# Two units of an LSTM stage on one core: unit 1 moved to one whole slot behind unit 0

### What is the reference?

```python
def lstm_last(Wih, Whh, bih, bhh, xs):            # xs: windows of p tokens
    def step(carry, x_t):
        h, c = carry
        g = x_t @ Wih.T + h @ Whh.T + (bih + bhh)
        i, f, gg, o = jnp.split(g, 4, axis=-1)
        c = sigmoid(f) * c + sigmoid(i) * tanh(gg)
        h = sigmoid(o) * tanh(c)
        return (h, c), None
...
x = layernorm(x + L0_gnn(x, W, adj))              # masked attention, 4 heads
h = relu(einsum('ts,bsh->bth', adj, x @ Wg0 + bg0))
h = relu(einsum('ts,bsh->bth', adj, h @ Wg1 + bg1))
for p in range(1, 5):                             # four LSTMs, p steps each
    nw = 128 // p
    wins = h[:, :nw * p, :].reshape(B * nw, p, 128)
    last = lstm_last(Wih[p - 1], Whh[p - 1], bih[p - 1], bhh[p - 1], wins)
    h = h.at[:, jnp.arange(nw) * p + (p - 1), :].set(last.reshape(B, nw, 128))
return layernorm(x + h)                           # x: (64, 128, 128) f32
```

### What does the change do?

A generator, turns, gives the order of slots for TensorE, ScalarE and VectorE alike: unit 0's slot k, then unit 1's slot k-1; unit 1's slot 10 of a pair stands behind unit 0's slot 0 of the next pair, and after the last pair in the tail. In the first pair unit 1 begins with its slot 1, behind unit 0's slot 2. Input products are issued ahead of their turn for unit 1's slot 3 alone (HOISTED; before, for unit 0's slots 5 and 8). VectorE makes the lo part of h at the end of each slot (before, unit 1's slots 3, 4, 6 and 7 made it behind the next cell of unit 0: LATE_LO). Unit 1's output activations stand in its slots 5 to 8 (before 6 to 9). The diff, cut to its core:

```diff
--- before.py
+++ after.py
@@ -969,9 +969,18 @@
                     nc.vector.tensor_tensor(lo, h32, hi.bitcast(F32), ALU.subtract).then_inc(split_ready[c], 1)
 
             n_pairs = units // 2
-            EARLY = 4
-            LATE_LO = (4, 5, 7, 8)
-            NORM_SLOTS = (6, 7, 8, 9)
+            HOISTED = (1, 3)
+            NORM_SLOTS = ((6, 7, 8, 9), (5, 6, 7, 8))
+
+            def turns(i, with_previous):
+
+                for step in range(n_slots):
+                    if with_previous or step > 0:
+                        yield 0, i, step
+                    if step == 0 and with_previous:
+                        yield 1, i - 1, n_slots - 1
+                    elif step > 1 or (step == 1 and with_previous):
+                        yield 1, i, step - 1
 
             def pairs(eng, body, tail):
 
@@ -994,7 +1003,7 @@
                     if k == 0 and with_previous:
                         pe.wait_ge(gate_ready[c], i * n_gates)
 
-                    hoisted = c == 0 and s == 1 and k > EARLY
+                    hoisted = (c, k) == HOISTED
 
                     def bank_free(gate):
                         last = gate_user(k, gate)
@@ -1080,22 +1089,26 @@
                                                  h_all[c][:, :, half * GB + b], ident[:])
                     mm.then_inc(rows_mm[c], 1)
 
+                def slot(c, i, k, with_previous):
+
+                    if slots[k][1] > 0 and (c, k) != HOISTED:
+                        products(c, i, k, with_previous, "inputs")
+                    products(c, i, k, with_previous, "rest")
+                    if (c, k + 1) == HOISTED:
+                        products(c, i, k + 1, with_previous, "inputs")
+
                 def body(i, with_previous):
-                    for k in range(n_slots):
-                        if k == 2 and not with_previous:
+                    for c, pair, k in turns(i, with_previous):
+                        if not with_previous and (c, k) == (0, 1):
+                            continue
+                        if not with_previous and (c, k) == (0, 2):
                             pe.wait_ge(h2_added, groups)
-                        for c in range(2):
-
-                            if slots[k][1] > 0 and not (c == 0 and slots[k][1] == 1 and k > EARLY):
-                                products(c, i, k, with_previous, "inputs")
-                            if with_previous or (k > 0 and (k, c) != (1, 0)):
-                                products(c, i, k, with_previous, "rest")
-                            if c == 0 and k >= EARLY and slots[k][1] == 0:
-                                products(0, i, k + 1, with_previous, "inputs")
-                            if with_previous and k < 2:
-                                rows(c, i, k, GATE_F)
+                        slot(c, pair, k, with_previous)
+                        if with_previous and k < 2:
+                            rows(c, pair, k, GATE_F)
 
                 def tail(i):
+                    slot(1, i - 1, n_slots - 1, True)
                     for c in range(2):
                         rows(c, i, 0, GATE_F)
                         rows(c, i, 1, GATE_I)
@@ -1111,29 +1124,33 @@
                                                    bias=unit_nmr[c][:, b:b + 1], scale=unit_rstd[c][:, b:b + 1])
                     return ins
 
+                def slot(c, i, k):
+
+                    for m in range(len(slot_gates(slots[k][1]))):
+                        step_gate(act, c, i, k, m)
+                    step_tanh(act, c, i, k)
+
                 def body(i, with_previous):
-                    for k, slot in enumerate(slots):
-                        if k == 2 and not with_previous:
+                    for c, pair, k in turns(i, with_previous):
+                        if not with_previous and (c, k) == (0, 1):
+                            step_tanh(act, c, pair, k)
+                            continue
+                        if not with_previous and (c, k) == (0, 2):
                             phase1_over(act)
-                        for c in range(2):
-                            if not with_previous and k == 0:
-                                continue
-                            if with_previous or (k, c) != (1, 0):
-                                for m in range(len(slot_gates(slot[1]))):
-                                    step_gate(act, c, i, k, m)
-                            step_tanh(act, c, i, k)
-                            if with_previous and k in NORM_SLOTS:
-                                n = NORM_SLOTS.index(k)
-                                if n == 0:
-                                    act.wait_ge(shift2_ready[c], i)
-                                ins = normalized(c, range(2 * n, 2 * n + 2))
-                                if k == NORM_SLOTS[-1]:
-                                    ins.then_inc(out_ready[c], 1)
+                        slot(c, pair, k)
+                        if with_previous and k in NORM_SLOTS[c]:
+                            n = NORM_SLOTS[c].index(k)
+                            if n == 0:
+                                act.wait_ge(shift2_ready[c], pair)
+                            ins = normalized(c, range(2 * n, 2 * n + 2))
+                            if k == NORM_SLOTS[c][-1]:
+                                ins.then_inc(out_ready[c], 1)
                     if with_previous:
                         for c in range(2):
                             act.wait_ge(out_sent[c], i * 16)
 
                 def tail(i):
+                    slot(1, i - 1, n_slots - 1)
                     for c in range(2):
                         for half in range(2):
                             act.wait_ge(shift2_ready[c], i + half)
@@ -1163,37 +1180,33 @@
                     ins.then_inc(moments2_ready[c], 1)
 
                 def body(i, with_previous):
-                    for k in range(n_slots):
-                        if k == 2 and not with_previous:
+                    for c, pair, k in turns(i, with_previous):
+                        if not with_previous and (c, k) == (0, 2):
                             phase1_over(dve)
-                        for c in range(2):
-                            if not with_previous and k == 0:
-                                continue
-                            step_cell(dve, c, i, k)
-                            if c == 0 and k in LATE_LO:
-                                step_lo(dve, 1, i, k - 1)
-
-                            if with_previous:
-                                if k < 2:
-                                    residual(c, i, k, GATE_F)
-                                elif k < 4:
-                                    statistics(c, i, k - 2)
-                                elif k == 4:
-                                    moments(c, i * 2, range(UB))
-                            step_h(dve, c, i, k)
-                            if not (c == 1 and k + 1 in LATE_LO):
-                                step_lo(dve, c, i, k)
+                        step_cell(dve, c, pair, k)
+                        if with_previous:
+                            if k < 2:
+                                residual(c, pair, k, GATE_F)
+                            elif k < 4:
+                                statistics(c, pair, k - 2)
+                            elif k == 4:
+                                moments(c, pair * 2, range(UB))
+                        step_h(dve, c, pair, k)
+                        step_lo(dve, c, pair, k)
                     if with_previous:
                         for c in range(2):
                             dve.wait_ge(out_ready[c], i)
 
                 def tail(i):
 
+                    step_cell(dve, 1, i - 1, n_slots - 1)
                     halves = [(c, half) for c in range(2) for half in range(2)]
                     for n in range(len(halves) + 2):
                         if n < len(halves):
                             c, half = halves[n]
                             residual(c, i, half, (GATE_F, GATE_I)[half])
+                        if n == 0:
+                            step_h(dve, 1, i - 1, n_slots - 1)
                         if n > 1:
                             c, half = halves[n - 2]
                             moments(c, i * 2 - 1 + half, range(half * GB, (half + 1) * GB))
```

### What does the profiler show before the change?

How to read it: one execution, slowest core, us unless ns; L and a number is a source line. 1 busy time by engine, 2 the same in 40 slices (tenths; PEclk the granted TensorE clock), 3 DMA queues, 4 the chain that set the end, 5 groups by cost and what they waited for, 6 DMA issues and landing times.

```text
span 508.5 us, 10858 instructions
## 1 busy us (share of the span) xinstructions
PE 458.2 (90%) x3629; PEld 381.4 (75%) x3644; DVE 416.4 (82%) x1015; ACT 374.3 (74%) x764; POOL 122.6 (24%) x171
## 2 busy tenths in 40 slices
PE   6788999999999979979989999899999899999881
PEld 3566788887878766657989588887779895889870
DVE  3889999999999987467777899777998577997675
ACT  1466788888888897766667867788766888666874
POOL 2755454444544322110000204000204002021004
PEclk9899999999999999999999999999999899999895
DMA  5502211121112110100000000002000010000022
GB/s 151 178 11 92 77 64 63 64 64 63 62 62 76 68 45 28 37 0 0 2 1 1 1 1 2 0 1 84 0 0 0 0 49 34 0 0 0 0 82 84
DMA packets 10834, 19.66 MB, mean 39 GB/s; under 512 B 1584, under 2 KB 2480, under 8 KB 10800
## 3 DMA queue, kind: packets, MB, share of 16 engines
q1 hardware_dynamic: 8496, 15.03, 8.9%
q10 hardware_dynamic: 2304, 4.20, 2.2%
HBM read 10.83 MB, written 4.19 MB: 30 GB/s over the span
## 4 chain that ended last, share of the span: by engine, by line
PE 44%; DVE 22%; ACT 22%; issue 9%; ACTq 1%; POOL 1%; DMA 1%; DVEq 0%; SPq 0%; POOLq 0%
PE psum L1011 12%; PE psum L1013 8%; ACT k_or_gates L918 8%; PE psum L284 3%; DVE sc L635 3%; ACT out_sb L1110 3%; PE psum L344 3%; PE psum L351 3%; DVE fc L939 3%; PE psum L302 3%; ACT pr L462 2%; DVE cell L942 2%; ACT tanh_c L925 2%; PE psum L278 2%; PE psum L328 2%
## 5 line engine op out<-in xcount | busy, mean ns | idle before, releaser
L918 ACT ACTIVATE k_or_gates<-psum,b_lstm 128x256 f32<-128x256 f32 (+2 forms) x312 | 151.9, 560 | 22.6 <-PE psum L1013 13.3
L1011 PE MATMUL psum<-h_split,w_hi 128*128 128x256 f32 (+2 forms) x576 | 142.3, 313 | 13.8 <-ACT k_or_gates L918 10.5
L1011 PEld LDWEIGHTS psum<-h_split,w_hi 128*128 128x128 f32 x576 | 101.2, 193 | 19.5 <-ACT k_or_gates L918 12.5
L1013 PE MATMUL psum<-h_step_split,w_hi 128*128 128x256 f32 (+2 forms) x384 | 93.5, 315 | 4.0 <-DVE h_step_split L969 3.7
L1011 PE MATMUL psum<-h_split,w_lo 128*128 128x256 f32 (+2 forms) x288 | 87.6, 310 | 0.0
L925 ACT ACTIVATE tanh_c<-cell 128x512 f32<-128x512 f32 (+2 forms) x88 | 45.2, 514 | 50.7 <-DVE cell L942 33.5
L1013 PEld LDWEIGHTS psum<-h_step_split,w_hi 128*128 128x128 f32 x384 | 65.7, 189 | 9.6 <-DVE h_step_split L969 4.9
L1013 PE MATMUL psum<-h_step_split,w_lo 128*128 128x256 f32 (+2 forms) x192 | 58.5, 311 | 0.0
L1011 PEld LDWEIGHTS psum<-h_split,w_lo 128*128 128x128 f32 x288 | 55.7, 193 | 1.5 <-issue 0.2
L462 ACT ACTIVATE pr<-sc 128x512 f32<-128x512 f32 x64 | 38.8, 640 | 18.4 <-DVE sc L635 18.4
L1232 POOL TENSOR_TENSOR h_split<-h_all,h_split 128x512 fp32r<-128x512 f32 x8 | 13.0, 1629 | 162.9 <-DVE h_split L961 162.9
(11 more groups left out here) (92 smaller groups left out, 843.3 us busy)
## 6 DMA issues: line engine op xcount, KB each, us to landing
xt<-x_cols SPq DMA_DIRECT2D x16, 256.0 KB, 2.9
xr<-x_rows SPq DMA_DIRECT2D x16, 256.0 KB, 2.7
x_rows<-x ACTq DMA_DIRECT2D x16, 256.0 KB, 3.2
out<-out_sb SPq DMA_DIRECT2D x6, 512.0 KB, 2.6
out<-out_sb SPq DMA_DIRECT2D x4, 256.0 KB, 2.0
w_raw<-w_ih SPq DMA_DIRECT2D x3, 256.0 KB, 3.4
w_raw<-w_hh SPq DMA_DIRECT2D x3, 256.0 KB, 3.8
w_in<-w_ih SPq DMA_DIRECT2D x1, 256.0 KB, 4.4
```

What stands on the lines that cost most here:

```text
L918: nc.scalar.activation(gates[c][:, gate, 0:n], psum[:, BANK[c][gate], 0:n], ACT.Tanh if gate == GATE_G else ACT.Sigmoid, bias=b_lstm[:, p ...
L1011: return nc.tensor.matmul(shaped(bank, slot)[:, batches], weights, h_view(h_split[c][:, x_part], slot)[:, batches], **flags)
L1013: return nc.tensor.matmul(bank, weights, h_step_split[c][:, x_part, 0:n], **flags)
```

### How fast was the old version?

| what | before |
|---|---|
| time, median of 3 runs | 508.96 us (508.83 to 509.68) |
| the profiled execution | 510.42 us, span 508.5 us |
| TensorE matmul busy | 458.2 us (90% of the span) |
| VectorE busy | 416.4 us (82%) |
| ScalarE busy | 374.3 us (74%) |
| GpSimd busy | 122.6 us (24%) |
| granted TensorE clock, mean | 0.977 of full speed |
| chain that ended last | PE 44%, DVE 22%, ACT 22%, issue 9% |

### Faster or slower?

The edit cost 0.82% of the run time.

The changed kernel takes 512.98 us (median of 6 runs, 512.56 to 514.34) where the kernel before takes 508.92 us (6 runs): a ratio of 1.0082, 95% interval 1.0068 to 1.0097. It is slower by about 4.1 us. The profiled executions are 512.61 us after and 510.42 us before; the one of before lies 1.5 us above its median, with two stretches of 3.4 us at the lower TensorE clock, so the two traces show less of the difference than the medians do.

What follows compares the result with a forecast made beforehand. The prediction took no engine to be full for long in the LSTM stage, with TensorE running dry where both units open an LSTM. It summed 509 - 9 + 3 = 503 us, 8 times in 10 between 496 and 511.

Steps and rivals of the forecast that it cites:

- That TensorE runs dry where both units open an LSTM, and that the lag takes these waits away: LSTM stage, step 0 of both units: waits on gate activations (10.5 us) and new h (3.7 us) should mostly go.
- That 9 of the 14.2 us come back: LSTM stage: of TensorE's 14.2 us of waits at step 0, 9 us were to shorten the kernel.
- What the change drops: Dropped parts in the LSTM stage: no term in the sum; only the other side had late low parts' loss delaying cells.
- That in the four-step LSTM the chain runs through ScalarE and VectorE, and the order within a slot stays: Four-step LSTM: chain includes output activations; ScalarE's 32.3 us of waits on the cell stay, so not all gain arrives.
- That start and end cost 1.5 us each: First pair: unit 1's second half-slot behind unit 0's next slot, 1.5 us; end: unit 1's last slot alone, 1.5 us.
- The strongest way to the other side: LSTM stage: ScalarE and VectorE pace it, idle time moves, cells delayed, start and end 4 to 5 us: 513; slower 0.20.

### Why was the prediction wrong?

The prediction was 503 us, between 496 and 511, faster at 0.73. Measured: 512.98 us, slower by 0.8%.

**The main cause.** The lag leaves a pair of units as long as it was, 70.84 us before and 70.81 after, and puts unit 1 one slot further behind: it ends 7.18 us after unit 0 in place of 2.47. These 4.7 us at the end are the loss; the medians differ by 4.1 us. The slot that is added there is the one that was taken from the start of the stage, where it had cost nothing: in the first pair unit 1's slot 1 had run while unit 0 waited for its own chain. With it moved away, unit 0's next slot came only 0.32 us earlier, and TensorE stood for 5.55 us.

**That TensorE runs dry where both units open an LSTM, and that the lag takes these waits away.** This step failed first. The two waits that the prediction added up to 14.2 us did go: those on the gate activations fell from 10.5 to 1.2 us, and those on the low part of h, 3.7 us, are no longer listed. But TensorE's waits on the high part of h rose from 3.3 to 16.0 us, so from 210 to 490 us it waited 17.2 us in all where it had waited 18.3; over two pairs in the middle 6.5 us where it had been 8.1. With the early input products and the late low parts alone taken from the kernel before, and its order kept, the same two waits went as well, and TensorE waited 19.3 us for the high part of h. They were the form that its waiting took with those two parts; dropping the parts gave it another, and of these 19.3 us the lag left 16.0.

**That 9 of the 14.2 us come back.** This step failed with it: none came back. What TensorE waits for lies mostly in slack: with a third of its products in slots 3 to 10 left out the kernel before took 505.0 us, 0.9% less, and a pair 69.92 us. Over two pairs of the change ScalarE's waits on TensorE fell by 7.5 us, and its waits on VectorE's cell rose by 8.0. VectorE is no single limit either: with the low parts of h cut down to a few elements the kernel before took 506.2 us, 0.6% less. In the last LSTM, in slots with output activations, ScalarE's own list takes 3.22 us from tanh to tanh in both kernels, without a wait for TensorE.

**What the change drops** stood at nothing in the sum. Without the early input products and the late low parts, and with its order kept, the kernel before took 516.7 us, 7.2 us more. At the full clock a pair without them is under 0.4 us longer; most of the rest lies in stretches at the lower TensorE clock, six in that trace where the kernel before has two. The lag had to make this good before it could win anything.

**That in the four-step LSTM the chain runs through ScalarE and VectorE, and the order within a slot stays.** Right, and it held for more of the stage than was granted. The output activation that the prediction cites for it, at 324.27 us, still belongs to the third step of LSTM 3, but the same chain has others in LSTM 4 (0.77 us at 330.46 us). After the change the chain from 280 to 355 us has less of TensorE in its three lines of products, 29.8% against 42.9%, and ScalarE still waits for the cell of the very slot that it works on, 0.59 us each time in the later steps of the last LSTM.

**That start and end cost 1.5 us each.** Mis-sized: nothing at the start, 4.7 us at the end. The prediction priced the products of unit 1's slot that were put back, but a slot is what all three engines do for it, and alone it runs at the pace of its own chain: 4.72 us from tanh to tanh, against 2.46 to 3.23 us when the other unit shares the turn in the last LSTM. Taking the lag back in the last pair alone gave 512.76 us: unit 1 then ended close behind unit 0, but unit 0 lost the time in which unit 1 caught up. The last pair took 72.74 us with the slot alone at its end and 71.36 us with the slot squeezed in, where a pair without it takes 68.27 us.

**The strongest way to the other side** was given as 513 us: ScalarE and VectorE pace nearly all of the stage, TensorE's idle time only moves, the dropped late low parts delay each next cell, start and end cost 4 to 5 us. That is near enough the 512.98 us measured, but in part by luck. Two of its terms were seen: the idle time moved, and the end cost 4.7 us. The others were not shown: VectorE lightened gave 0.6%, ScalarE was never lightened, and the late low parts were not tried alone in the kernel before; put back into the change, they made it 520.4 us. How the 7.2 us of the two dropped parts divide between them stays open, and so does how the loss with the late low parts under the lag divides between 10.5 us of waits of TensorE on them and two more stretches at the lower clock. No run separates what the lower clock at the start of the changed kernel took from it; the estimate is 0.8 us.

### What carries over to other kernels?

Before crediting the waits of one engine, ask what the tuned kernel already does about them, and add up all waits of that engine before and after: a wait that goes may come back under another name. Whether the waits are worth anything is shown by a run in which that engine has less to do. A lag between two interleaved streams is a debt of one piece of work; it pays only if the middle gets faster by more than that piece costs alone at the end, here 4.5 us against nothing won in four pairs. Two remedies for the same stall need not add up, and here they worked against each other.

### What did the runs show of the hardware?

Two things were not expected. At the start of the stage TensorE stood without work from 217.24 to 222.79 us, and from 219.2 us the granted clock was the lower one, 1.2 GHz, for 6.8 us (windows of the changed kernel; the clock is the third number from the end):

```profile
219.20:226.00 6.80, 3.21 (x11) 2.69 (x12) 3.47 (x6) 1.86 (x4) 1.65 (x1) 0.50 0.00 0
```

In that stretch products of 256 columns came 0.21 us apart, where they come 0.12 us apart at 2.4 GHz. For the nine products of unit 0's slot that fell into it that is, as an estimate, 0.8 us.

And VectorE is slower where it meets GpSimd. While GpSimd makes a low part of h, a VectorE multiplication that takes 0.42 us elsewhere took 1.37 us (the timeline of the changed kernel):

```profile
285.07 1.27 POOL L1245 TENSOR_TENSOR h_split<-h_all,h_split 128x512 fp32r<-128x512 f32 x1 [63.34 <-DVE h_split L961]
285.26 1.37 DVE L936 TENSOR_TENSOR ig<-k_or_gates 128x256 f32<-128x256 f32 x1 [0.26 <-ACT k_or_gates L918]
```

In the next two pairs the multiplication behind it (L939) met GpSimd and took 1.50 and 1.49 us. Before, the same work of GpSimd met other instructions of VectorE, and stretched one from 0.69 to 0.99 us. What this costs the changed kernel was not tried. The Trainium skill, "GPSIMD Engine Reference", section "Key points", states that GpSimd shares its SBUF interfaces with VectorE and that VectorE instructions with two SBUF inputs contend; this trace agrees, with the 1.37 us beside it.
